# Expert loop written out, K=32 products on row groups in the small experts' second layer, first four expert tiles fetched as whole rows

### What does this kernel compute?

```
# first mixture: 32 x 4 small experts of width 32, tokens in groups of 32
permuted = einsum('bntd,bntes->bnesd', grouped, perm)
inner = relu(einsum('bnesd,esdf->bnesf', permuted, W1) + b1)
result_permuted = einsum('bnesf,esdf->bnesd', inner, W2) + b2      # f is 32
result = einsum('bnesd,bntes->bntd', result_permuted, perm)
...
# second mixture: 8 experts, hidden size 2048, top 2 of 8, 1280 slots for each expert
buf = zeros((E * C + 1, D)).at[pos].set(xk); disp = buf[:E * C].reshape(E, C, D)
h = silu(einsum('ecd,ehd->ech', disp, fc1_w) + fc1_b[:, None, :])
y = einsum('ech,ehd->ecd', h, fc2_w) + fc2_b[:, None, :]
combined = sum(gates[..., None] * ybuf[pos], axis=1)
res = hidden_states + combined; layer norm of res
```

### Which lines change?

In groups_results, w2_t loses its axis of four zero-padded copies, the clearing by GpSimd goes, ScalarE makes one copy of 128 partitions a set, and TensorE multiplies 32-partition slices of the weights with the same slices of the hidden layer, the four slices in turn, each into its own PSUM bank. One semaphore step now stands for the whole set instead of one for each bank. In experts, the loop over the experts is written out eight times on every engine, the weights are split four chunks ahead instead of five and the first step of an expert's first block splits none, and the first four token tiles of the first expert are fetched as whole rows into y, transposed by TensorE and split straight from PSUM, after the first two chunks of weights.

```diff
@@ -739,12 +739,12 @@
         sem = lambda n: nc.alloc_semaphore("s_" + n)
         rows = sb("rows", [P, ES, N])
         w = sb("w", [P, WB, NPS, F])
-        w2_t = sb("w2_t", [P, 2, 4, QPS, P])
+        w2_t = sb("w2_t", [P, 2, QPS, P])
         res, b2 = sb("res", [ES, 2, GPT, P]), sb("b2", [ES, D])
         p_a = ps("p_a", [P, 2, 512])
         p_w = ps("p_w", [P, 4, 512])
         p_o = ps("p_o", [P, 2, 512])
-        s_z, s_b, s_w = sem("zeros"), sem("bias"), [sem("w%d" % n) for n in range(WB)]
+        s_b, s_w = sem("bias"), [sem("w%d" % n) for n in range(WB)]
         s_wt, s_wte, s_w2, s_w2e = sem("w2_transposed"), sem("w2_copied"), sem("second"), [sem("second_copied_%d" % q) for q in range(4)]
         s_rt, s_rte, s_o, s_res = sem("result_transposed"), sem("result_copied"), sem("combined"), sem("res")
         block = cx.enter_context(nc.Block())
@@ -758,25 +758,21 @@
                     sp.dma_start(w[:, j % WB], a["L0_ffn_W2"][NPS * j:NPS * (j + 1), bass.ds(c * P, P), :]
                                  .rearrange("e p f -> p e f")).then_inc(s_w[j % WB], 16)
 
-        @block.gpsimd
-        def _(g):
-            nc.gpsimd.memset(w2_t[:], 0.0).then_inc(s_z, 1)
-
         @block.scalar
         def _(act):
             copy = lambda out, src, s: nc.scalar.activation(out, src, ACT.Copy).then_inc(s, 1)
-            act.wait_ge(s_z, 1)
             with act.Fori(0, DC) as c:
+                def weights(j):
+                    act.wait_ge(s_wt, SETS * c + j + 1)
+                    act.wait_ge(s_w2, SETS * c + (j - 1 if j >= 2 else 0))
+                    copy(w2_t[:, j % 2].rearrange("p a d -> p (a d)"), p_a[:, j % 2, :], s_wte)
+
+                weights(0)
                 for j in range(SETS):
-                    n = SETS * c + j
-                    act.wait_ge(s_wt, n + 1)
-
-                    act.wait_ge(s_w2, 4 * SETS * c + (4 * j - 4 if j >= 2 else 0))
-                    for q in range(4):
-                        r = slice(F * q, F * q + F)
-                        copy(w2_t[r, j % 2, q].rearrange("p a d -> p (a d)"), p_a[r, j % 2, :], s_wte)
+                    if j + 1 < SETS:
+                        weights(j + 1)
+                    act.wait_ge(s_w2, SETS * c + j + 1)
                     for q in range(2):
-                        act.wait_ge(s_w2, 4 * n + q + 1)
                         copy(rows[:, NPS * j + q:NPS * (j + 1):4, :], p_w[:, q, :].rearrange("p (a n) -> p a n", a=QPS), s_w2e[q])
 
         @block.vector
@@ -784,9 +780,8 @@
             v.wait_ge(s_b, 16)
             with v.Fori(0, DC) as c:
                 for j in range(SETS):
-                    n = SETS * c + j
+                    v.wait_ge(s_w2, SETS * c + j + 1)
                     for q in range(2, 4):
-                        v.wait_ge(s_w2, 4 * n + q + 1)
                         nc.vector.tensor_copy(rows[:, NPS * j + q:NPS * (j + 1):4, :],
                                               p_w[:, q, :].rearrange("p (a n) -> p a n", a=QPS)).then_inc(s_w2e[q], 1)
 
@@ -811,7 +806,7 @@
             with pe.Fori(0, DC) as c:
                 def weights(j):
                     pe.wait_ge(s_w[j % WB], 16 * (SETS // WB * c + j // WB + 1))
-                    pe.wait_ge(s_wte, 4 * SETS * c + 4 * (j - 1 if j >= 2 else 0))
+                    pe.wait_ge(s_wte, SETS * c + (j - 1 if j >= 2 else 0))
                     pe.wait_ge(s_rte, NT * c)
                     for q in range(QPS):
                         last = nc.tensor.transpose(p_a[:, j % 2, q * P:(q + 1) * P],
@@ -820,13 +815,15 @@
 
                 def second(j):
                     n = SETS * c + j
+                    pe.wait_ge(s_wte, n + 1)
                     for q in range(4):
-                        pe.wait_ge(s_wte, 4 * n + q + 1)
                         pe.wait_ge(s_w2e[q], n)
-                        for e in range(QPS):
-                            last = mm(p_w[:, q, e * N:(e + 1) * N], w2_t[:, j % 2, q, e, :], k.inner[:, QPS * j + e, :],
+                    for e in range(QPS):
+                        for q in range(4):
+                            r = slice(F * q, F * q + F)
+                            last = mm(p_w[:, q, e * N:(e + 1) * N], w2_t[r, j % 2, e, :], k.inner[r, QPS * j + e, :],
                                       start=True, stop=True)
-                        last.then_inc(s_w2, 1)
+                    last.then_inc(s_w2, 1)
 
                 weights(0)
                 for j in range(SETS):
@@ -1466,11 +1463,12 @@
     assert sum(n for _, n in BLOCKS) == SLOT_TILES
     LAST = len(BLOCKS) - 1
     STEPS = len(BLOCKS) * HC
-    AHEAD = 5
+    AHEAD = 4
     LOOK = 2
     TURN = 5
-    SPLIT_NEXT = (2, 4, 9, 11, 13)
+    SPLIT_NEXT = (2, 4, 9, 11)
     BIAS_AT = 4
+    START = BLOCKS[0][1]
     assert len(SPLIT_NEXT) == AHEAD
     with ExitStack() as cx:
         sb = lambda n, s, d=F32: cx.enter_context(nc.sbuf_tensor("e_" + n, s, d))
@@ -1492,6 +1490,7 @@
         s_tr, s_hi, s_split = sem("w1_transposed"), sem("w_high"), sem("w_split")
         s_b1, s_b1t, s_b1f, s_b1r, s_b2 = (
             sem("b1_loaded"), sem("b1_transposed"), sem("b1_first_block"), sem("b1_other_blocks"), sem("b2"))
+        s_start = [sem("got_at_start%d" % n) for n in range(BLOCKS[0][1])]
         s_got, s_rt, s_rh, s_rl = [sem("got0"), sem("got1")], sem("rows_transposed"), sem("rows_high"), sem("rows_split")
         s_l1, s_silu, s_hh, s_hl, s_l2 = sem("layer1"), sem("silu"), sem("hidden_high"), sem("hidden_split"), sem("layer2")
         s_yb, s_y, s_added, s_weight = sem("y_biased"), sem("y"), sem("added"), sem("weight")
@@ -1512,22 +1511,21 @@
 
         def split_at(blk, c, last):
 
-            if blk == 0 and 0 <= c and c + AHEAD < HC:
-                return c + AHEAD
+            if blk == 0 and 1 <= c <= HC - AHEAD:
+                return c + AHEAD - 1
             if blk == LAST and c in SPLIT_NEXT and not last:
                 return HC + SPLIT_NEXT.index(c)
             return None
 
         def each_expert(eng, body):
 
-            with eng.Fori(0, E - 1) as e:
-                body(e, False)
-            body(E - 1, True)
+            for e in range(E):
+                body(e, e == E - 1)
 
         @block.sync
         def _(sp):
             sp.dma_start(b1_n, a["L1_ffn_fc1_b"].rearrange("e (c p) -> (e c) p", p=P)).then_inc(s_b1, 16)
-            with sp.Fori(0, E) as e:
+            for e in range(E):
                 for c in range(HC):
                     slot = c % 2
                     sp.wait_ge(s_split, HC * e + (c - 1 if c >= 2 else 0))
@@ -1578,7 +1576,7 @@
                             continue
                         if n + 2 == SLOT_TILES:
                             for u in range(2):
-                                g.wait_ge(s_got[u], 64 * SLOT_TILES // 2 * (e + 1))
+                                g.wait_ge(s_got[u], 64 * (SLOT_TILES // 2 * (e + 1) - START // 2))
                             gap()
                             nc.gpsimd.tensor_copy(index[:], k.parts[:, bass.ds(e + 1, 1)].rearrange("p o q t -> p (o q) t")
                                                   ).then_inc(s_idx, 1)
@@ -1590,13 +1588,13 @@
                     for t in range(tiles):
                         add_rows(e, first + t, t)
 
+            for n in range(START):
+                g.indirect_dma_start(y[:, n, :], None, k.normed_rows,
+                                     bass.IndirectOffsetOnAxis(ap=k.slots[:, n:n + 1], axis=0)).then_inc(s_start[n], 16)
             nc.gpsimd.tensor_copy(index[:], k.parts[:, 0]).then_inc(s_idx, 1)
             g.wait_ge(s_idx, 1)
-            gather(0)
-            gather(1)
-            for n in range(2, 2 + BLOCKS[0][1]):
-                g.wait_ge(s_rt, n - 1)
-                gather(n)
+            gather(START)
+            gather(START + 1)
             each_expert(g, body)
             g.wait_ge(s_added, 16 * SLOT_TILES * E)
 
@@ -1631,11 +1629,13 @@
                     if (t := turned(blk, c, last)) is not None:
                         rows(e, t)
 
-            for n in range(max(AHEAD, BLOCKS[0][1])):
-                if n < AHEAD:
-                    weights(0, n)
-                if n < BLOCKS[0][1]:
-                    rows(0, n)
+            for n in range(2):
+                weights(0, n)
+            for n in range(START):
+                act.wait_ge(s_rt, n + 1)
+                copy(rows_h[:, :, n * P:(n + 1) * P], p_y[:, n, :].rearrange("p (b s) -> p b s", b=DC), s_rh)
+            for n in range(2, AHEAD):
+                weights(0, n)
             each_expert(act, body)
 
         @block.vector
@@ -1657,7 +1657,7 @@
                 v.wait_ge(s_split, n + 1)
 
             def transpose_rows(e, n):
-                v.wait_ge(s_got[n % 2], 64 * (SLOT_TILES // 2 * e + n // 2 + 1))
+                v.wait_ge(s_got[n % 2], 64 * (SLOT_TILES // 2 * e + n // 2 + 1 - START // 2))
```

(23 more changed lines are left out.)

### Where does the old version spend its time?

How to read it: one execution, slowest core, us unless ns; L and a number is a source line. 1 busy time by engine, 2 the same in 40 slices (tenths; PEclk the granted TensorE clock), 3 DMA queues, 4 the chain that set the end, 5 groups by cost and what they waited for, 6 DMA issues and landing times. The chain is left out here.

```text
span 3263.2 us, 47956 instructions
## 1 busy us (share of the span) xinstructions
PE 2869.9 (88%) x16968; PEld 2391.3 (73%) x16968; DVE 1731.9 (53%) x3196; ACT 807.2 (25%) x1418; POOL 734.5 (23%) x854
## 2 busy tenths in 40 slices
PE   6999866799989973899999999999999999999920
PEld 5777745788856642788798898897897888988920
DVE  4555478556646657635535545445346355355239
ACT  2333223533312220312212212222122122122100
POOL 1111010000013213223223232232222231322125
PEclk9999998899987977899999999999999999999965
DMA  4000004421011161312413223223223123232045
GB/s 159 2 3 3 1 4 67 77 32 26 13 48 45 49 231 34 103 36 51 99 26 77 73 45 77 63 44 93 43 49 101 23 62 87 36 81 53 16 136 189
DMA packets 288158, 200.54 MB, mean 61 GB/s; under 512 B 154624, under 2 KB 222064, under 8 KB 287984
## 3 DMA queue, kind: packets, MB, share of 16 engines
q1 hardware_dynamic: 260592, 145.92, 15.9%
q0 software_dynamic: 21760, 41.97, 7.6%
q10 hardware_dynamic: 5632, 10.28, 0.9%
HBM read 143.04 MB, written 55.05 MB: 61 GB/s over the span
## 5 line engine op out<-in xcount | busy, mean ns | idle before, releaser
L1753 PE MATMUL e_p_h<-e_rows_h,e_w_h 128*128 128x384 f32 (+1 forms) x1536 | 546.0, 355 | 27.3 <-DVE e_rows_l L1667 27.3
L1677 DVE CAST e_hid_h<-e_hid 128x384 fp32r<-128x384 f32 (+1 forms) x384 | 148.6, 387 | 764.7 <-PE e_p_y L1772 568.1
L1755 PE MATMUL e_p_h<-e_rows_h,e_w_l 128*128 128x384 f32 (+1 forms) x1536 | 545.6, 355 | 0.0
L1754 PE MATMUL e_p_h<-e_rows_l,e_w_h 128*128 128x384 f32 (+1 forms) x1536 | 544.4, 354 | 0.0
L1770 PE MATMUL e_p_y<-e_w_h,e_hid_h 128*128 128x512 f32 x1280 | 502.6, 393 | 22.6 <-DVE e_hid_l L1679 22.4
L1772 PE MATMUL e_p_y<-e_w_h,e_hid_l 128*128 128x512 f32 x1280 | 505.7, 395 | 0.0
L1771 PE MATMUL e_p_y<-e_w_l,e_hid_h 128*128 128x512 f32 x1280 | 504.8, 394 | 0.0
L1556 POOL DMA_INDIRECT e_got<-normed_rows,e_index x320 | 322.7, 1008 | 89.4 <-issue 83.6
L1753 PEld LDWEIGHTS e_p_h<-e_rows_h,e_w_h 128*128 128x128 f32 x1536 | 289.5, 189 | 59.8 <-issue 28.0
L1551 POOL TENSOR_TENSOR e_pool_gap<-ones 128x1 f32<-128x1 f32 x184 | 49.3, 270 | 1235.3 <-DVE e_y L1695 828.0
L1754 PEld LDWEIGHTS e_p_h<-e_rows_l,e_w_h 128*128 128x128 f32 x1536 | 289.3, 188 | 31.2
(11 more groups left out here) (293 smaller groups left out, 4013.0 us busy)
## 6 DMA issues: line engine op xcount, KB each, us to landing
e_w_raw<-in_L_ffn_fc_w SPq DMA_DIRECT2D x512, 64.0 KB, 2.0
e_w_raw<-in_L_ffn_fc_w SPq DMA_DIRECT2D x128, 256.0 KB
x_resident<-in_x SPq DMA_DIRECT2D x8, 1024.0 KB
f_w<-in_L_ffn_W SPq DMA_DIRECT2D x32, 256.0 KB, 4.2
s_w<-in_L_ffn_W SPq DMA_DIRECT2D x32, 256.0 KB, 3.8
x_rows<-x_resident SPq DMA_DIRECT2D x8, 1024.0 KB, 4.3
normed_rows<-r_xn SPq DMA_DIRECT2D x8, 1024.0 KB, 4.5
sum_rows<-r_xn SPq DMA_DIRECT2D x8, 1024.0 KB, 6.6
```

Of the source, the lines that this page charges most:

```text
L1677: nc.vector.tensor_copy(hid_h[:, bank, 0:w], hid[:, 0:w]).then_inc(s_hh, 1)
L1753: mm(o, hi, rows_h[:, b, cols], start=b == 0, stop=False)
L1754: mm(o, hi, rows_l[:, b, cols], start=False, stop=False)
L1755: last = mm(o, lo, rows_h[:, b, cols], start=False, stop=b == DC - 1)
```

### How fast was the old version?

| what | value |
|---|---|
| median of three runs | 3262.64 us |
| profiled execution, its time | 3264.88 us |
| profiled execution, span | 3263.2 us |
| mean granted TensorE clock | 0.934 |
| busy: TensorE, its weight loads | 2869.9 us (88%), 2391.3 us (73%) |
| busy: VectorE, ScalarE, GpSimd | 1731.9, 807.2, 734.5 us |
| second layer of the small experts, TensorE's products (s_p_w) | from 622.3 to 869.2 us |
| each copy of s_p_w to s_rows | ScalarE 597 ns, VectorE 691 ns |
| VectorE waiting for s_p_w in that phase | 97.9 us |
| start of an expert (copy of its weights, e_weight) | first 1320.5, eighth 2927.2 us |
| TensorE waiting for the low part of the hidden layer | 22.4 us, 15 times, longest 2.6 us |

### Did it help?

Change in run time: -2.4%.

The changed kernel takes 3182.76 us (median of four runs, 3180.18 to 3190.45) against 3263.74 us (four runs of the kernel before, 3260.35 to 3267.94), a ratio of 0.9755 (95% interval 0.9734 to 0.9777): 81 us faster.

The account below looks back on a forecast made before the run. TensorE was taken to bound the kernel wherever the change acts, waiting in three places; savings of 32, 17 and 28 us sum to 77 us, giving 3186 us, range 3168 to 3212 us.

Parts of the forecast that it names:

- The small experts' second layer: Small experts' second layer: a set of 16 products every 3.0 us instead of 4.00, saving 32 us over 32 sets.
- The start of the large experts: Large experts' start: first product near 1300 us instead of 1316.47, with two more chunks before the second layer; 17 us saved.
- From expert to expert: Borders between large experts: without VectorE's loop jump and the first step's split, 4 us x 7 = 28 us saved.
- clock term: Behind TensorE's 2.25 us wait at each expert border, granted clock averages 0.72 over 6 us, costing another 1.7 us.
- a few microseconds to be given back: Large experts: VectorE having one chunk less in hand may give a few microseconds back.
- The feared stalls of straight-line code: Eight written-out experts: fetching code might stall every engine 10 us an expert, 80 us more, about 3270 us; slower given 0.03.

### Why was the prediction right, and where its steps were mis-sized?

The kernel became 81 us faster (3263.74 to 3182.76 us, ratio 0.9755) where 77 us and 3186 us had been forecast. Three parts make up nearly all of it: the small experts' products over row groups (36.8 us), VectorE no longer standing still at the jump of its loop over the large experts (25.2 us), and a shorter start of the large experts (15.6 us). The first and the second were also measured by themselves, the start was not. Each part was sized somewhat wrong, too low once and too high twice, and the errors cancel: 77.6 us in the traces against 77.

**The small experts' second layer: 32 us forecast, 36.8 us in the profiled execution.** The step was: 16 products over 32 partitions take about 1.2 us when the row groups take turns, then VectorE's two copies must be done before the next set, 3.0 us a set instead of 4.00. The chain was right and its length mis-sized: a set comes every 2.67 us, because the two copies take 1.29 us from start to end and the two handovers 0.06 and 0.15 us, not 0.2 us each. That alone would have given 32 x 1.33 = 43 us, and the sets of the four column blocks did get 44.5 us shorter. But 7.7 us were lost again behind the blocks, a term that the forecast did not have: the transposes and products that follow each block, whose code is unchanged, took some 2 us longer each time (39.9 to 41.8 us behind the second block), at a granted clock of 0.92 instead of 1.00. At the start of the phase, where TensorE was now busy for 21 of 30 us instead of 29, the granted clock was 0.67 instead of 0.90, and a set at half the clock (1.2 GHz) takes 3.58 us. The Trainium skill, "TensorEngine Tiling (Array Packing)", section "PSUM Bottleneck", says that once tiling has made TensorE faster the copies out of PSUM may bound the work; the trace agrees, with 1.17 us of products and 1.29 us of copies in a set of 2.67 us. That the order of the products is what does it was shown with one edit, the four products of a row group placed behind each other: 2.86 us instead of 1.17 at full clock, 5.10 instead of 2.09 at half, and the phase took 110.4 us more. In turn, neighbours differ in their row group and in the PSUM bank that they write; which of the two counts was not tested. With the small experts' part alone in the kernel before, its phase took 253.1 us instead of 285.4.

**The start of the large experts: 17 us forecast, 15.6 us measured**, from the bias transpose to the second layer's first product (38.9 us before, 23.3 after). The first product of the first layer was forecast some 16.5 us earlier; against the bias transpose it comes 14.3 us earlier. The step that was too short is the one from the second chunk's transpose to the first product, with a split and four subtractions between them: some 4 us forecast, 6.3 us measured. The reason held: the four rounds of gathering, transposing and splitting on one staging tile no longer stand in front of TensorE. No run has this part by itself, so the 15.6 us are read from the two traces; in the others the old start took 37.2 to 38.9 us and the new one 23.8 to 25.6. By the medians it is an estimated 12 us, what is left of 81 us when the small experts' part (42 us by itself) and the written-out loops (27 us by themselves) are taken off; but the first of these kernels spread over 27 us, so this says little more than that the part is real.

**From expert to expert: 28 us forecast, 25.2 us measured** (first to last product of the second layer, 1795.0 to 1769.8 us). The forecast took VectorE's 3.18 us of standing still for the jump of its hardware loop, and that was right. It was mis-sized in its count and in its clock term: 4 us at each of seven borders, 2.25 us of waiting and 1.7 us for the clock behind it. But the loop jumps back only six times, and at the seventh border, where it is left, neither VectorE nor TensorE stands still. TensorE's waits at the six borders came to 14.2 us, and the granted clock dropped behind only four of them, by the forecast's own 1.7 us each 6.8 us: 21 of the 25.2 us. The rest lies in part in smaller waits and was not broken down. The forecast also named two edits together, the loop written out and no splitting of a chunk in an expert's first step. Only the first counts. With the loop written out on VectorE alone and nothing else changed, the kernel took 3234.99 us, 25.8 us less than the kernel before beside it (3260.77), and the stretch 1772.3 us. With it written out on every engine but VectorE it took 3264.42 us, ratio 1.0015 (0.9996 to 1.0034), and the stretch 1794.6 us. With the loops put back in the changed kernel, and no split in the first step, the stretch was 1791.8 us: VectorE stood still for 3.00 us again, and TensorE's wait only moved from the low part of the hidden layer (22.4 us in all) to the fifth chunk's weights (21.0 us). So the main cause of this part is that VectorE stands still for 2.9 to 3.5 us at each jump back (24 jumps in four traces), and in this kernel it owes TensorE something within those microseconds. In each of these gaps, about 1 us in, the trace has a packet of 8 KB on a queue for instructions; at the border without a jump it has none. The Trainium skill, "Runtime: NRT & Kernel Launch", section "Instruction fetch mechanics", says that a taken branch to code outside the fetched window has to wait for that code to be fetched; the gaps and the packets in them agree with it. The packets took 0.3 to 0.9 us, the profile does not say which engine they are for, and what fills the rest of the 3 us is not shown.

**The rest of the forecast.** It allowed a few microseconds to be given back because weights are split four chunks ahead and not five. None were: TensorE waits 6.5 us in all for split weights, and with five chunks ahead and the loops written out it waited 6.6 us for the hidden layer instead, 1769.8 against 1771.1 us for the stretch. The feared stalls of straight-line code did not come either: with all loops written out the stretch got shorter by 24 us, and over the whole kernel the two queues that carry instructions moved 1.72 and 0.43 MB where they had moved 1.88 and 0.48 MB.

**What was not forecast and what stays open.** In the profiled executions the single attention, whose code is unchanged, took 8.8 us less (193.4 to 184.6 us), at a granted clock of 0.85 instead of 0.79. That is variation: the same code took between 184.6 and 200.9 us in the eight traces, in step with the clock, and 200.8 us in a trace of a kernel that had the new small experts. The totals spread likewise: the kernel before ranged from 3239.60 to 3269.11 us in 13 runs, the one with the small experts' part alone from 3210.31 to 3237.52 us in four. With that part alone the median was 42 us below before, while its phase was shorter by 32 to 38 us in the traces; whether it shifts the clock of what follows on average is not settled. That the total came within 4 us of the forecast is luck in part: this variation, and three errors of size that cancel.

### What carries over to other kernels?

When a trace shows an engine standing still at a loop's border and the releaser named for it had ended long before, look whether the same border has no gap where the loop is left; if so, take it as the jump, and ask what that engine owes the busiest one in those microseconds; writing out the loop on that one engine may be enough (25.8 us with VectorE's alone, 26.6 us with all). A contraction of 32 gains from row groups if neighbouring products lie in different groups and banks (1.17 against 2.86 us for 16 products); here the copies out of PSUM then set the pace. Moving work out of the first step behind a jump only moved the wait to the next thing that was owed. And count the jumps: a loop over seven experts has six.

### What did the hardware show that was not expected?

At the jump back of a hardware loop VectorE stood still for 2.9 to 3.5 us, with an 8 KB instruction packet in each gap, and not at all where the loop was left, while writing out the loops of TensorE, ScalarE, GpSimd and SyncE changed nothing that can be measured (ratio 1.0015, 0.9996 to 1.0034).

Products over 32 partitions, with four of one row group behind each other, kept TensorE busy for 53 of 60 us and yet had a granted clock of only 0.60 in that stretch (0.71 in an earlier one); with all 128 partitions the clock in the same phase was 1.00 from 650 us on. An engine that the trace calls busy can still run at half its clock, and the 16 products then take 5.10 us instead of 2.86.
